# Transition into attention and order inside a batch: patches before rows, two bank pairs for the first keys, head matrix moved, squares and shift row reordered

### Which function is being tuned?

```python
h_img = (unfold3x3(x) * sigmoid(relu(unfold3x3(x) @ W1 + b1) @ W2 + b2)) @ W3 + b3   # 16 x 3136 x 64
h_txt = six layers of (layernorm, 8-head attention with distance bias, gelu MLP)      # 16 x 77 x 64
h = concat(h_img, layernorm(h_txt))                                                   # 16 x 3213 x 64
# linear attention on layernorm(h), 4 heads of 32, 4 memory slots
xn = rmsnorm(layernorm(h), g_pre)
q, k, v = split(xn @ w_qkv)
q = softmax(q, over the 32 features of a head) * 32 ** -0.5
k = softmax(concat(mem_k, k), over the sequence)
context = k @ concat(mem_v, v)
h = h + rmsnorm((context, q) @ w_out + b_out, g_out)
# experts: one of 8 for each token, with a capacity
logits = layernorm(h) @ gate_w + gate_b
h = h + prob * expert[argmax](layernorm(h))      # tokens over the capacity get nothing
```

### What was edited?

Seven edits, none of which alters what is computed:

- The sync engine issues the patches of tile n+2 ahead of the load of batch 0's rows `X`.
- The products for the gate's head matrix (`centre` by `gate_s`, `WOT` by `GO`) and their copies move from behind the last text norm into tiles 1 and 2 of the last four, in banks 7 and 6.
- TensorE starts batch 0's transposes and keys when the last text feed-forward has been added (`f2_add`), no longer when the head matrix is there. Batch 0's key products alternate between two pairs of banks, so a product waits for the maximum of the one before the last.
- In a pass, TensorE multiplies out the keys' shift row (`NKP`) ahead of the transposes of the queries, no longer behind them.
- ScalarE squares batch b+1's centred rows at the end of group 0, no longer in group 1 behind the copy of the queries; VectorE sums the squares ahead of the second norm's variance (`p_v3`), no longer behind it.
- VectorE centres the rows right behind their mean, and adds the output bias to `MM` behind the queries of group 1, no longer ahead of them.
- `MOST` goes from 17 to 19 scatters before the second power.

```diff
--- before.py
+++ after.py
@@ -373,6 +373,12 @@
 
 
         TA, TB, T2, CTX = 4, 5, 6, 7
+        GA, GB_ = 7, 6
+
+        def key_banks(b, n):
+
+            return 1 if isinstance(b, int) and b == 0 and n % 2 else TA
+
         NG = -(-CH // 4)
         XO = HID + 8
         TURNS = -(-NP // 4)
@@ -516,14 +522,14 @@
             for n in range(4):
                 i = LAYERS * PER_LAYER + n
                 b, g = tile_place(LAYERS, n)
+                if n < 2:
+                    sp.wait_ge(z["prod_done"], NCH * i + NCH)
+                    load_tile(n % 2, *tile_place(LAYERS, n + 2))
                 if n == 0:
                     for par in range(2):
                         sp.wait_ge(stored[par], 16 * (LAYERS * PER_LAYER // 2) + 16)
                     sp.wait_ge(z["h_text"], 16)
                     load_x(0, 0)
-                if n < 2:
-                    sp.wait_ge(z["prod_done"], NCH * i + NCH)
-                    load_tile(n % 2, *tile_place(LAYERS, n + 2))
                 store_tile(i, n % 2, b, g)
             load_x(1, 1)
             sp.wait_ge(z["ln_out"], LN_LAST + 1)
@@ -784,10 +790,19 @@
                     text_values(LAYERS * NB - 1, 3)
                 turn_out(i - 1)
                 if n == 3:
+                    pe.wait_ge(z["g_cp"], 2)
                     chain_tile(i, K, 1, LAYERS - 1, LAYERS * NB - 1)
                 else:
                     gates(i, 2, NCH)
                     conv(i + 1, (n + 1) % 2, LAYERS * 9 + (n + 1) // 2 + 1)
+                if n == 1:
+                    pe.wait_ge(z["ao_done"], LAYERS * NB + 1)
+                    mm(PS[:, GA, 0:E], centre[:, :], gate_s[:, :])
+                    nc.tensor.transpose(PS[0:C, GB_, 0:P], wout_s[:, 0:C], ident[:, :]).then_inc(z["g_mm"], 1)
+                if n == 2:
+                    pe.wait_ge(z["g_cp"], 1)
+                    mm(PS[:, GA, 0:E + 1], WOT[:, :], GO[:, :])
+                    mm(PS[:, GB_, 0:E + 1], boutT_s[:, :], GO[:, :]).then_inc(z["g_mm"], 1)
                 if n == 3:
                     pe.wait_ge(z["gelu_done"], K * 2 + 1)
                     ffn_up(K, 1)
@@ -803,12 +818,7 @@
 
 
 
-            mm(PS[:, TA, 0:E], centre[:, :], gate_s[:, :])
-            nc.tensor.transpose(PS[0:C, TB, 0:P], wout_s[:, 0:C], ident[:, :]).then_inc(z["g_mm"], 1)
-            pe.wait_ge(z["g_cp"], 1)
-            mm(PS[:, TA, 0:E + 1], WOT[:, :], GO[:, :])
-            mm(PS[:, TB, 0:E + 1], boutT_s[:, :], GO[:, :]).then_inc(z["g_mm"], 1)
-            pe.wait_ge(z["g_cp"], 2)
+            pe.wait_ge(z["f2_add"], K + 2)
 
             def turn_x(n):
 
@@ -906,11 +916,15 @@
 
 
                 pe.wait_ge(z["f_trc"], TURNS * b + n + 1)
-                if n:
+                if isinstance(b, int) and b == 0:
+                    if n > 1:
+                        pe.wait_ge(z["f_kmx"], n - 1)
+                elif n:
                     pe.wait_ge(z["f_kmx"], TURNS * b + n)
                 o = KW * n
                 w = min(KW, NP * CP - o)
-                for half, bank in ((0, TB), (1, TA)):
+                low = key_banks(b, n)
+                for half, bank in ((0, low + 1), (1, low)):
                     rows = slice(C * half, C * half + C)
                     last = mm(PS[:, bank, 0:w], WQ[rows, QW:QW + HID], XNT[par][rows, o:o + w])
                 last.then_inc(z["f_km"], 1)
@@ -966,11 +980,11 @@
                         context(b, par, g)
                     if pre and 2 <= g < 6:
                         pe.wait_ge(z["f_trc"], TURNS * (b + 1) + g - 1)
-                    for bq, pq, gq in lagged(b, par, g, 1, grp, post1):
-                        turn_q(bq, pq, gq)
                     if pre and g == 6:
                         pe.wait_ge(z["f_nk"], b + 2)
                         mm(PS[0:2, TA, 0:P], NKP[:, :], ident[:, :]).then_inc(z["f_nkr"], 1)
+                    for bq, pq, gq in lagged(b, par, g, 1, grp, post1):
+                        turn_q(bq, pq, gq)
                     if post1 and 1 <= g < 3:
                         outputs(b, par, 2 * g - 1)
                     if pre and 4 <= g < 6:
@@ -1186,8 +1200,6 @@
                         copy_q(bq, pq, gq)
                     if post2 and g == 0 and b <= NB:
                         square_h2(par, 13, 20)
-                    if pre and g == 1 and b >= 0:
-                        square_x(b)
                     if post2 and g == 3:
                         act.wait_ge(z["p_d"], b - 1)
                         fn(EX[:, :, :], D[:, :, :], ACT.Exp).then_inc(z["p_ex"], 1)
@@ -1216,6 +1228,8 @@
                     if pre and g == 6:
                         act.wait_ge(z["f_nk"], b + 2)
                         fn(EM[:, :], memk_s[:, :], ACT.Exp, bias=NK[1 - par][:, :]).then_inc(z["f_em"], 1)
+                    if pre and g == 0 and b >= 0:
+                        square_x(b)
                     if post2 and g == 0 and b <= NB:
                         square_h2(par, 20, CH)
                     if post1 and g == 6 and b < NB:
@@ -1311,7 +1325,7 @@
                 if post2:
                     scatter(b - 2, par, range(MOST, CH))
 
-            MOST = 17
+            MOST = 19
             pool.wait_ge(z["wts"], 16 * CLEARS)
             all_batches(pool, batch)
 
@@ -1550,10 +1564,12 @@
                 ve.tensor_tensor(XC[:, :, :], X[1 - par][:, :, :], bc(fs[:, :].unsqueeze(2), BX), ALU.add
                                  ).then_inc(z["f_xc"], 1)
 
+            def sum_squares(cp, b):
+                dve.wait_ge(z["f_sq"], b + 2)
+                cp.after(ve.reduce_sum(vv[:, CH:2 * CH], SQ[:, :, :], AX))
+
             def root_x(cp, b, par, post1):
                 fs = FS[1 - par]
-                dve.wait_ge(z["f_sq"], b + 2)
-                cp.after(ve.reduce_sum(vv[:, CH:2 * CH], SQ[:, :, :], AX))
                 cp.after(ve.tensor_scalar(vv[:, 0:CH], vv[:, CH:2 * CH], 1.0 / C, LN_EPS, ALU.mult, ALU.add))
 
                 cp.after(ve.scalar_tensor_tensor(vv[:, CH:2 * CH], vv[:, 0:CH], 1e-24, vv[:, CH:2 * CH],
@@ -1587,6 +1603,21 @@
                 ve.tensor_tensor(FX[1 - par][:, :], FX[1 - par][:, :], XS_[1 - par][:, 0, :], ALU.mult
                                  ).then_inc(z["f_fy"], 1)
 
+            def head_columns(n):
+
+                dve.wait_ge(z["g_mm"], n)
+                if n == 1:
+                    ve.tensor_copy(WOT[:, :], PS[0:C, GB_, 0:P])
+                    for half in range(2):
+                        ve.tensor_copy(G2[C * half:C * half + C, half, :], PS[C * half:C * half + C, GA, 0:E])
+                    ve.tensor_scalar(GO[:, E:E + 1], goutc_s[:, 0:1], float(C) ** -0.5, None, ALU.mult)
+                    ve.tensor_scalar(GO[:, 0:E], PS[0:C, GA, 0:E], goutc_s[:, 0:1], float(C) ** 0.5, ALU.mult, ALU.mult
+                                     ).then_inc(z["g_cp"], 1)
+                else:
+                    ve.tensor_copy(wout_s[:, C:CX], PS[:, GA, 0:E + 1])
+                    ve.tensor_scalar(bout_s[:, C:CX], PS[:, GB_, 0:E + 1], 1.0 / AH, None, ALU.mult
+                                     ).then_inc(z["g_cp"], 1)
+
             half_layers(dve, step)
             K = 2 * LAYERS - 1
             cp0 = Chain(dve, z["fd"], 0)
@@ -1603,13 +1634,16 @@
                     attention_consts()
                 if n == 1:
                     ln_variance(2 * K + 2, GB, NB)
+                    head_columns(1)
                     sum_x(cp0, -1, 1, -1)
                 if n == 2:
                     dve.wait_ge(z["ffw"], FFW * LAYERS)
                     ln_scale(2 * K + 2, 0, GB, NB)
                     add_bias2(K, 1)
                     centre_x(-1, 1)
+                    head_columns(2)
                 if n == 3:
+                    sum_squares(cp0, -1)
                     root_x(cp0, -1, 1, False)
                     scale_x(-1, 1)
                     factor_x(cp0, -1, 1)
@@ -1621,16 +1655,6 @@
             ln_scale(2 * K + 3, 2, GB, NB)
 
 
-            dve.wait_ge(z["g_mm"], 1)
-            ve.tensor_copy(WOT[:, :], PS[0:C, TB, 0:P])
-            for half in range(2):
-                ve.tensor_copy(G2[C * half:C * half + C, half, :], PS[C * half:C * half + C, TA, 0:E])
-            ve.tensor_scalar(GO[:, E:E + 1], goutc_s[:, 0:1], float(C) ** -0.5, None, ALU.mult)
-            ve.tensor_scalar(GO[:, 0:E], PS[0:C, TA, 0:E], goutc_s[:, 0:1], float(C) ** 0.5, ALU.mult, ALU.mult
-                             ).then_inc(z["g_cp"], 1)
-            dve.wait_ge(z["g_mm"], 2)
-            ve.tensor_copy(wout_s[:, C:CX], PS[:, TA, 0:E + 1])
-            ve.tensor_scalar(bout_s[:, C:CX], PS[:, TB, 0:E + 1], 1.0 / AH, None, ALU.mult).then_inc(z["g_cp"], 1)
 
             mk = Chain(dve, z["crd"], 0)
             mk.after(ve.reduce_max(KM[:, 4:5], memk_s[:, :], AX))
@@ -1682,7 +1706,8 @@
             def max_keys(b, n):
                 w = min(KW, NP * CP - KW * n)
                 dve.wait_ge(z["f_km"], TURNS * b + n + 1)
```

(15 more changed lines are left out.)

### Where does the old version spend its time?

One profiled execution on the slowest core, in us unless ns is written; L12 is line 12 of the kernel. 1 busy time (PEld: TensorE's weight loads), 2 busy tenths in 40 slices (PEclk: granted clock), 3 DMA queues, 4 the chain that ended last, 5 costly groups with the idle time before them and its releaser, 6 DMA issues.

```text
span 2801.3 us, 53992 instructions
## 1 busy us (share of the span) xinstructions
PE 2299.5 (82%) x18477; PEld 1629.0 (58%) x18477; DVE 2003.5 (72%) x4542; ACT 1599.8 (57%) x4013; POOL 1249.4 (45%) x1141
## 2 busy tenths in 40 slices
PE   7999999999999998698888888888870566666663
PEld 5777677667776776476666666666660333333331
DVE  6777777776877776678888888888863466656664
ACT  3555555555555554366667666676660565555553
POOL 1000111001101010003777777777777577777777
PEclk9999999999999999697788887888875788888886
DMA  5323323233332233001211121111111233332221
GB/s 114 101 75 89 89 79 91 79 84 87 85 91 84 82 92 78 18 18 40 49 38 41 45 49 35 32 34 41 31 19 31 62 89 85 83 86 70 63 60 29
DMA packets 211249, 178.32 MB, mean 64 GB/s; under 512 B 104162, under 2 KB 189393, under 8 KB 211042
## 3 DMA queue, kind: packets, MB, share of 16 engines
q1 hardware_dynamic: 176162, 158.92, 21.4%
q0 software_dynamic: 34880, 16.62, 3.1%
HBM read 114.99 MB, written 73.50 MB: 67 GB/s over the span
## 4 chain that ended last, share of the span: by engine, by line
PE 38%; issue 22%; POOL 21%; DVE 9%; DMA 6%; ACT 3%; POOLq 1%; SPq 1%; DVEq 0%; ACTq 0%
PE PS L602 34%; POOL slots_scratch L1296 16%; DMA out<-OE,IDX 5%; POOL out L1326 4%; PE PS L672 2%; ACT S L1029 1%; PE PS L651 1%; DVE QT L1889 1%; DVE QT L1886 1%; DVE QT L1888 1%; DVE OE L1890 1%; DVE QT L1879 1%; PE PS L656 1%; DVE QT L1883 1%; ACT L1029 1%
## 5 line engine op out<-in xcount | busy, mean ns | idle before, releaser
L1296 POOL DMA_INDIRECT slots_scratch<-ROW,SLOT x432 | 534.7, 1238 | 129.8 <-issue 129.8
L1326 POOL DMA_INDIRECT out<-OE,IDX x436 | 460.9, 1057 | 149.4 <-issue 117.0
L1386 DVE SCALAR_TENSOR_TENSOR TS<-S,PA 128x448 f32<-128x448 f32 x448 | 269.0, 621 | 126.9 <-ACT S L1029 126.2
L1029 ACT ACTIVATE S<-PS,b2c 128x448 f32<-128x448 f32 (+1 forms) x560 | 316.9, 629 | 66.9 <-PE PS L602 65.2
L1029 ACT ACTIVATE RX<-R 126x64 f32<-126x64 f32 x436 | 156.3, 429 | 280.1 <-DMA WE<-experts_scratch 214.7
L602 PE MATMUL PS<-WQ,XNT 64*119 64x128 f32 x2592 | 298.0, 338 | 19.3
L1283 POOL COPY XB<-XNt 77x128 f32<-77x128 f32 x96 | 50.0, 521 | 567.6 <-PE PS L602 475.1
L602 PEld LDWEIGHTS PS<-WQ,XNT 64*119 64x119 f32 x2592 | 221.1, 215 | 106.1 <-PE PS L602 70.4
L602 PE MATMUL PS<-H,w2c 64*128 64x224 f32 x2240 | 281.6, 379 | 0.0
L1270 POOL TENSOR_TENSOR strs<-st,halfneg 77x8 f32<-77x8 f32 x26 | 42.5, 1636 | 459.0 <-DVE st L1359 459.0
L602 PE MATMUL PS<-TS,w3c 128*64 128x224 f32 x2240 | 234.4, 356 | 0.0
(11 more groups left out here) (244 smaller groups left out, 5126.6 us busy)
## 6 DMA issues: line engine op xcount, KB each, us to landing
PA<-in_x_pad SPq DMA_DIRECT2D x224, 145.0 KB, 3.0
PB<-in_x_pad SPq DMA_DIRECT2D x224, 116.0 KB, 2.9
WE<-experts_scratch SPq DMA_DIRECT2D x109, 193.5 KB
slots_scratch<-zeros SPq DMA_DIRECT2D x96, 178.5 KB, 2.9
R<-slots_scratch SPq DMA_DIRECT2D x109, 133.9 KB
X<-h_scratch SPq DMA_DIRECT2D x16, 803.2 KB
out<-ROW SPq DMA_DIRECT2D x16, 803.2 KB
h_scratch<-OT SPq DMA_DIRECT2D x112, 112.0 KB, 1.9
```

What stands on the lines that cost most here:

```text
L1029: return nc.scalar.activation(o, i, f, **kw)
L1296: gp.indirect_dma_start(out=slots_d[:, :], out_offset=bass.IndirectOffsetOnAxis(ap=SLOT[par][:, j:j + 1], axis=0), in_=ROW[par][:, j, :], ...
L1326: gp.indirect_dma_start(out=out_rows, out_offset=bass.IndirectOffsetOnAxis(ap=IDX[q][:, k4:k4 + 1], axis=0), in_=OE[q][:, k4, :], in_offse ...
L1386: ve.scalar_tensor_tensor(TS[0:m, c, :].rearrange("p (r w) -> p r w", w=HW), S[0:m, c, :].rearrange("p (r w) -> p r w", w=HW), 1.0, views( ...
```

### How long did it take before?

| | |
|---|---|
| median of 3 runs | 2803.7 us (2801.25 to 2807.59) |
| the profiled execution | 2803.17 us, span 2801.3 us |
| TensorE matmul | 2299.5 us busy, 82% of the span |
| VectorE (DVE) | 2003.5 us, 72% |
| ScalarE (ACT) | 1599.8 us, 57% |
| GpSimd (POOL) | 1249.4 us, 45% |
| mean granted TensorE clock | 0.874 of full speed |

### Did it help?

Run time went down by 2.4%.

The changed kernel takes 2738.54 us (2730.49 to 2738.74, 4 runs) against 2805.48 us before: ratio 0.9756, 95% interval 0.9734 to 0.9778. That is 67 us less where 49 were forecast; 2738.54 lies inside the forecast range of 2735 to 2785, near its lower end.

What follows compares the result with a forecast made beforehand. In attention VectorE is nearly full and its own waits are the price; before it the core waits in turn. Transition 18 us plus attention 31 us give 49 us, 2755 us, between 2735 and 2785.

Steps and rivals of the forecast that it cites:

- attention: VectorE's waits for squares and keys' shift row: 2.6 us in about 14 batches, 36 us, discounted to 31.
- The transition: Between image/text stage and attention: patches first, head matrix out of the tail, earlier shift of the keys; 18 us.
- I take 1.6: In attention, of VectorE's 1.87 us wait a batch for the squares, starting two steps earlier saves 1.6.
- 1.0: In attention, of VectorE's 1.73 us wait a batch for the shift row, 1.0 saved; queries' transposes still precede the key product.
- 36 us; I discount to 31: Attention's 2.6 us in about 14 batches, lowered to 31 us since TensorE or GpSimd may catch some.
- The discount: In attention, 36 us lowered to 31 because TensorE or GpSimd may catch some of the gain.
- the strongest rival: In attention, later variance lets GpSimd pace VectorE: 14 batches lose about 2 us each, 2814 us; slower 0.03.
- The output bias: In attention, its sum, formerly inside another wait, moves behind the queries; hence 1.6 us taken for the squares.

### Why was the prediction right, and which term was too small?

The forecast was faster, at 2755 us; measured were 2738.5 us. Its mechanism holds, and one term, attention, was sized too low.

**Main cause of the gain: two waits of VectorE in each pass of attention.** VectorE runs its program in order, so a wait for ScalarE's squares or for TensorE's shift row delays all that stands behind it. The Trainium skill says the same of this engine ("TensorE: Matmul & The Clock Gate", "Architectural detail: the array is 16× 32×32, not 1× 128×128": ACT and DVE are strict FIFO), and the trace agrees: with the 1.87 us wait gone, the roots came 1.98 us earlier, and from there to the next shift a steady pass took 35.6 us before and 35.5 after. The earlier squares give 1.98 us a pass and the earlier shift row 1.25 us net, together 3.23 of the 3.25 us by which a steady pass got shorter, 57.87 to 54.62 us; over all 15 passes the two profiles differ by 49.6 us (ten passes gained 3.2 to 3.4 us each, the first 0.7, and two that were long before 6.4 and 5.2). Putting back the transition alone left 2753.8 us, so the edits in attention alone gave 51 of the 67 us. Putting back the squares alone cost 40 us, the shift row alone 37 us.

**The transition, forecast 18 us, measured 19.4 in the profile.** Of the 9.12 us that TensorE waited for patches, the forecast counted 7; the wait fell to 2.44 us and the end of the text norm came 6.9 us earlier; VectorE now waits 2.98 us for batch 0's rows, and what that costs was not tested. From the norm's end to the keys' shift 6 us were forecast, and 6.0 measured, for 18.5 before. With this part put back the kernel took 15 us more; single runs of one kernel spread by 8 us and more here, and other pairs of profiles give 17 to 23 us, so these are not told apart from 18.

**The term that was too small: attention, "I take 1.6", "1.0", "36 us; I discount to 31".** Of the 1.87 us wait for the squares the forecast took 1.6, of the 1.73 us wait for the shift row 1.0, and 31 of the resulting 36 us; 50 us were measured in the profile and 51 us with the transition alone put back. The squares brought 1.98: beside the 1.87 us wait, VectorE had taken 0.83 us from the queries' normalisation to the instruction ahead of the squares and now takes 0.60, while the bias added there takes only 0.15; and the shift row brought 1.25. The discount, for TensorE or GpSimd catching some of it, had no row behind it: in the changed kernel neither took the gain back. With the output bias and 17 scatters put back the time stayed at 2742.2 us, so GpSimd's idle time ahead of its powers (3.1 us a pass then, none in the changed kernel at the second power) was slack. This also answers the strongest rival, that the later variance would make GpSimd the pace and cost 28 us: GpSimd starts its second power later, and VectorE shows no wait for it.

**The output bias.** The forecast counted no gain from moving it behind the queries, only the cost of the sum there. Right: its 1.42 us wait vanished, and the wait for the exponential behind it grew to 1.88 us. With the bias back ahead of the queries and 17 scatters it was the other way round, and a steady pass took 54.8 us for 54.6. A wait that stands ahead of a later one that ends at a fixed time is worth next to nothing.

**What the forecast did not see.** The two gains do not add when taken singly. The waits themselves are 28 us (1.98 in 14 passes) and 19 us (1.25 in 15); putting back either alone cost 40 and 37 us. With the squares put back the 15 passes took 855.5 us, as long as with both waits (856.0): the gain of the early shift row was lost with them. The undisturbed passes have exactly the length that the wait explains, 56.60 and 55.86 us, and the others are up to 4 us longer, with TensorE at half clock for longer (27.3 us instead of 17.1) or a second time in the pass (mean clock 0.73 instead of 0.85), while VectorE's work is the same. In one such pass four key products that took 1.07 us at full clock took 1.96 us right behind the fall, and VectorE waited for the keys for 3.2 us that the short pass did not have. With TensorE's pause filled while the shift row was put back, the time fell by 25 us, and the passes sort by the clock: 54.4 us at a mean of 0.91, 55.2 at 0.88, 58.3 at 0.82 and 59.5 at 0.80. The kernel before, with both waits, and the changed one, with neither, mostly had steady passes. In their steady passes there was one half-clock stretch, 17.1 or 20.5 us long, which ended within some 21 us of the shift; this is one in the kernel before (stretch; its length; busy us and instructions of TensorE, its weight load, VectorE, ScalarE and GpSimd; granted TensorE clock; DMA share; GB/s):

```profile
1499.70:1520.20 20.50, 15.97 (x74) 11.41 (x74) 14.31 (x31) 14.22 (x61) 14.79 (x12) 0.50 0.29 60
```

What decides where it falls and how long it lasts was not settled.

### What carries over to other kernels?

Where one in-order engine is nearly full, add up its own waits by pass, follow each to the next wait behind it, and count only what that one does not swallow; the distance between two fixed instructions in both traces shows it to within a tenth of a microsecond. Do not take a discount for other engines without a row that names the engine and its slack. And when parts of a change are undone one by one, compare pass by pass and look at the granted clock of each: a part's cost in the total can be twice its wait.

### What did the runs show of the hardware?

TensorE's granted clock fell to half in nearly every pass of attention, and in the steady passes always around the place where TensorE pauses for VectorE in group 6 (4.38 us with the shift row put back). In the changed kernel the pauses are these two, from TensorE's timeline, and the fall comes with the first, at 1407.8 us:

```profile
1408.17 0.59 PE L608 MATMUL PS<-ident,NKP 128*2 128x128 f32 x2 [1.88 <-DVE NKP L1739]
1410.67 1.02 PE L912 MATMUL PS<-ident,QN 119*128 119x119 f32 x4 [1.92 <-DVE QN L1691]
```

The four transposes of 1.02 us took 0.57 us at full clock one group earlier. The clock then stands at half for 17.1 to 27.3 us although TensorE was busy for most of that time (13.92 of 17.1 us, 23.20 of 27.3). The Trainium skill says in "TensorE: Matmul & The Clock Gate" (Part 1) that the throttled state is the default and activity releases it. A fall beside the pause, at 1407.8 us, agrees with that. But a pause of that length is not needed: with the squares put back the clock fell at 1752 us although TensorE had not been idle for more than 0.75 us at a time since 1716 us, and in the changed kernel with its pauses filled it fell though no idle time of TensorE was above 1.1 us. Nor is it explained here that the clock stays low through so much work.

With 24 transposes added in the changed kernel's pauses one pass ran at full clock throughout and took 51.39 us; the same pass takes 54.68 us without them. But the pass ahead of it took 57.57 us for 52.58, and other passes of that run up to 60.35 us. So the half clock may cost some 3 us even in a steady pass, which is not shown: a filling that keeps every pass at full clock was not found.
